# Block widths, ring places, early adds and a few extra products at the start of a one-core graph layer

## The diff under test

The first blocks are 224, 256 and 320 columns wide instead of 192, 256 and 352; three blocks together are 800 columns both times, and all others stay 352. VectorE now sums the second half of the last chunk in the first four blocks instead of three, and the constants, which are loaded when k reaches EARLY, are loaded one block later. The places of the first 14 chunks in the ring come from a table, the later ones from seven fixed places of 11 units. An add stands five chunks behind its products for the chunks 0, 1, 2, 5, 8 and 9, where before it did for every added chunk below 8; so those of 4 and 6 move back by one chunk, and those of 8 and 9 forward by one. Ahead of the first block's products TensorE multiplies 16 times squares of the first chunk with themselves; the first real product starts the banks anew.

```diff
--- before.py
+++ after.py
@@ -22,8 +22,16 @@
 PARTS = CHUNKS + 1
 CUTS = (0, 2, 5)
 WIDE = 352
-WIDTHS = [192, 256] + [WIDE] * 22
-EARLY = 3
+WIDTHS = [224, 256, 320] + [WIDE] * 21
+EARLY = 4
+
+
+FIRST_PLACES = (0, 7, 14, 21, 31, 40, 49, 58, 68, 0, 11, 23, 33, 44)
+PLACES, PHASE = 7, 5
+
+SOONER = (0, 1, 2, 5, 8, 9)
+WARM = 4
+WARM_AFTER = 2
 FAST = 2
 EPS = 1e-5
 
@@ -74,20 +82,18 @@
         return chunk_of(n) % 2
 
 
-
     PLACE, OVER = [], []
-    cursor = 0
     for n in range(SEQ + CHUNKS):
-        size = TILES * (WIDTHS[n // CHUNKS] if n < SEQ else WIDE)
-        if cursor + size > RING:
-            cursor = 0
-        below = [m for m in range(n) if PLACE[m][0] < cursor + size and cursor < PLACE[m][1]]
+        wide = WIDTHS[n // CHUNKS] // SQ if n < SEQ else MOST
+        g = FIRST_PLACES[n] if n < len(FIRST_PLACES) else (n - len(FIRST_PLACES) + PHASE) % PLACES * MOST
+        a, b = (v * TILES * SQ for v in (g, g + wide))
+        assert b <= RING
+        below = [m for m in range(n) if PLACE[m][0] < b and a < PLACE[m][1]]
         OVER.append(max(below) if below else None)
-        PLACE.append((cursor, cursor + size))
-        cursor += size
+        PLACE.append((a, b))
 
     def adds_after(n):
-        return [m for m in range(SEQ - CHUNKS) if is_added(m) and m + (5 if m < 2 * CHUNKS else 6) == n]
+        return [m for m in range(SEQ - CHUNKS) if is_added(m) and m + (5 if m in SOONER else 6) == n]
 
     SUMS = [g * (PARTS - 1 if k < EARLY else PARTS) for k, g in enumerate(GROUPS)]
     SUMS_BEFORE = [sum(SUMS[:k]) for k in range(BLOCKS + 1)]
@@ -379,6 +385,15 @@
                     mm = nc.tensor.matmul(aggw_ps[u][:, b * D:b * D + D], agg[:, s, rows], w_sb, start=True, stop=True)
                 mm.then_inc(aggw_done, 1)
 
+
+
+            pe.wait_ge(summed, SUMS_BEFORE[0] + (CHUNKS - 1) * GROUPS[0] + WARM_AFTER)
+            for i in range(WARM):
+                for q in range(QUARTERS):
+                    strip = slice(SQ * q, SQ * q + SQ)
+                    nc.tensor.matmul(bank[0][:, q, :], chunk_store(0)[strip, 0, 0:D], chunk_store(0)[strip, :, 0:SQ],
+                                     start=True, stop=True, skip_group_check=True)
+
             for n in range(SEQ - CHUNKS + 1):
                 if not continues(n) and n >= 2:
                     m = max(m for m in range(n) if side_of(m) == side_of(n))
```

## What the kernel has to compute

```python
# N = 8192, D = 128, everything in float32; adj is symmetric in its pattern, not in its values
deg = jnp.sum(adj, axis=0) + 1.0            # column sums
dinv = deg ** (-0.5)
adj_ = dinv[:, None] * adj * dinv[None, :]
support = input @ weight
out = adj_ @ support + input @ self_weight + bias
out = jax.nn.relu(out) + input
mu = jnp.mean(out, axis=-1, keepdims=True)
var = jnp.mean((out - mu) ** 2, axis=-1, keepdims=True)
return (out - mu) * jax.lax.rsqrt(var + LN_EPS) * ln_gamma + ln_beta
```

## Where the time went without the edit

| what | us |
|---|---|
| median of 3 runs (lowest, highest) | 1000.79 (999.38, 1001.2) |
| the profiled execution's own time | 997.51 |
| span of its trace | 995.7 |
| TensorE busy (matmuls) | 922.8 |
| of that the products of adj, L353, 8192 instructions | 888.9 |
| VectorE, ScalarE, GpSimd busy | 827.7, 720.6, 235.0 |
| idle time of TensorE that ended at a scaled x (L287), 3 times, longest | 42.3, 30.7 |

### Its profile

One profiled execution on the slowest core, in us unless ns is written; L12 is line 12 of the kernel. 1 busy time (PEld: TensorE's weight loads), 2 busy tenths in 40 slices (PEclk: granted clock), 3 DMA queues, 4 the chain that ended last, 5 costly groups with the idle time before them and its releaser, 6 DMA issues.

```text
span 995.7 us, 21516 instructions
## 1 busy us (share of the span) xinstructions
PE 922.8 (93%) x8448; PEld 450.5 (45%) x8448; DVE 827.7 (83%) x720; ACT 720.6 (72%) x2607; POOL 235.0 (24%) x442
## 2 busy tenths in 40 slices
PE   0777999999999999999999999999999999999971
PEld 0333444444444444444444444444444444445551
DVE  6999988798788798798798798798798797866687
ACT  5565978877777787787787777877878878741564
POOL 0223033022022022022121121120220230230677
PEclk9988999999999999999999999999999999999995
DMA  9999999989999889999899999999999999999112
GB/s 287 336 362 363 355 303 351 322 311 351 316 316 351 302 327 344 311 327 333 308 346 326 315 340 321 315 337 326 315 335 320 315 345 317 315 220 177 34 57 81
DMA packets 280902, 299.53 MB, mean 301 GB/s; under 512 B 41104, under 2 KB 278672, under 8 KB 280800
## 3 DMA queue, kind: packets, MB, share of 16 engines
q1 hardware_dynamic: 280640, 297.83, 90.7%
q0 software_dynamic: 160, 0.33, 0.1%
HBM read 293.93 MB, written 4.19 MB: 299 GB/s over the span
## 4 chain that ended last, share of the span: by engine, by line
PE 81%; SPq 8%; DVE 4%; DMA 3%; issue 1%; ACT 1%; POOL 1%; DVEq 0%; ACTq 0%; POOLq 0%
PE bank L353 80%; SPq L214 7%; DMA store<-in_adj_dram 3%; SPq L200 2%; DVE store L548 1%; ACT store L456 1%; PE bank L370 1%; DVE agg L521 1%; PE bank L379 1%; DVE shift L539 1%; DVE agg L490 0%; DVE partial L496 0%; ACT store L448 0%; DVE mean_var L528 0%; DVE store L597 0%
## 5 line engine op out<-in xcount | busy, mean ns | idle before, releaser
L353 PE MATMUL bank<-store,xs 32*128 32x512 f32 x8192 | 888.9, 591 | 45.2 <-POOL xs L287 42.3
L419 ACT ACTIVATE junk<-store 128x512 bf16<-128x512 f32 (+1 forms) x1255 | 666.1, 532 | 207.4 <-DVE store L479 125.2
L479 DVE STREAM_TRANSPOSE store<-store 128x1408 f32<-128x1408 f32 (+2 forms) x384 | 597.8, 1584 | 132.6 <-DMA store<-in_adj_dram 127.3
L353 PEld LDWEIGHTS bank<-store,xs 32*128 32x128 f32 x8192 | 418.4, 186 | 508.8 <-issue 453.9
L419 ACT ACTIVATION_READ_ACCUMULATOR junk<-store 128x1 f32 x1255 | 234.3, 187 | 0.0
L490 DVE TENSOR_TENSOR agg<-agg,bank 128x2048 f32<-128x2048 f32 x65 | 146.3, 2250 | 0.1
L251 POOL TENSOR_TENSOR first_sum<-partial 128x11 f32<-128x11 f32 (+2 forms) x24 | 5.1, 211 | 459.3 <-ACT junk L419 459.3
L287 POOL TENSOR_TENSOR xs<-xs,dinv 128x256 f32<-128x256 f32 (+3 forms) x72 | 67.3, 948 | 5.3
L281 POOL TENSOR_TENSOR dinv<-degree,minus_half 128x2 f32<-128x2 f32 (+3 forms) x48 | 59.1, 1232 | 1.9
L261 POOL TENSOR_TENSOR row_sum<-partial 128x11 f32<-128x11 f32 (+2 forms) x24 | 5.0, 208 | 226.9 <-ACT junk L419 214.7
L456 ACT ACTIVATE store<-store,shift,rstd 128x128 f32<-128x128 f32 x64 | 26.4, 482 | 26.4 <-DVE shift L539 26.4
(11 more groups left out here) (31 smaller groups left out, 121.1 us busy)
## 6 DMA issues: line engine op xcount, KB each, us to landing
store<-in_adj_dram SPq DMA_DIRECT2D x352, 704.0 KB, 7.8
xs<-in_x_dram SPq DMA_DIRECT2D x88, 176.0 KB, 3.5
store<-in_adj_dram SPq DMA_DIRECT2D x16, 512.0 KB, 8.8
store<-in_adj_dram SPq DMA_DIRECT2D x16, 384.0 KB, 7.1
store<-in_x_dram SPq DMA_DIRECT2D x16, 256.0 KB, 6.0
out_dram<-store SPq DMA_DIRECT2D x16, 256.0 KB, 2.3
xs<-in_x_dram SPq DMA_DIRECT2D x4, 128.0 KB, 6.9
xs<-in_x_dram SPq DMA_DIRECT2D x4, 96.0 KB, 5.5
```

Of the source, the lines that this page charges most:

```text
L353: mm = nc.tensor.matmul(to[:, q, :], xs[strip, k % 2, g, :], tiles[strip, :, SQ * g:SQ * g + SQ], start=g == 0 and not continues(n), stop= ...
L419: nc.scalar.activation(junk[:, count[0] % 2, 0:size].rearrange("p (t r) -> p t r", r=SQ), chunk_store(n)[:, tiles, SQ * g:SQ * g + SQ], AC ...
L479: nc.vector.transpose(here, here).then_inc(transposed, 1)
```

## A guess before measuring

TensorE was taken to bound the kernel; 3.5 us from four moved groups and 0.4 us from sums made about 4 us, less the loads' shrinking lead, hence 3.5 us in all: 997.3 us, range 995.0 to 1000.3.

## Measured

New time over old: 0.9962, so close to no change.

The kernel after took 996.59 us (median of 6 runs, 995.94 to 997.34), the kernel before 1000.21 us (6 runs, 999.38 to 1001.47): a ratio of 0.9962, 95% interval 0.995 to 0.9974, so 3.6 us or 0.4% faster. The profiled execution after took 995.94 us, with a span of 994.1 us. The profiled execution before, at 997.51 us, was faster than all its timed runs, so a second trace of before (999.12 us) is shown among the experiments.

The account below looks back on a forecast made before the run.

Parts of the forecast that it names:

- four groups of products: Blocks 0 and 1 take four groups more into TensorE's waiting time, four fewer follow block 2's start: 3.5 us go.
- The 0.4 us from shorter sums: Block 2's sum over 320 columns takes about 0.3 us off 3.09, its transpose about 0.15 off 1.65.
- Block 3 was ready: Block 3, needed some 4 us sooner, just follows: the half moved to VectorE takes about 4 us off ScalarE's queue.
- the microsecond allowed for: Loads may not follow: TensorE's lead, with 0.32 us already waited at 163.68, may shrink by a microsecond or so.
- The extra products: Ahead of block 0: they warm only that block, whose end isn't binding, and give little.
- The feared slower end: Block 1 starts about 3 us later, block 2's last load slips 6 us: about 1003.5 us; chance of slower 0.08.

## Review

### Why the prediction held

The forecast was 997.3 us, faster, because four groups of products move ahead of block 2's start; measured were 996.59 us. The mechanism was right. That the sum came out within a microsecond is in part luck: the widths with their places alone gave 4.7 us, more than forecast, and the other parts together took about 1 us back, which the forecast had only in part.

**The main cause, the work that moves, is shown.** The new widths with their places, and nothing else of the change, took 995.39 us against 1000.06; all the other parts on the old widths took 1001.40 against 1000.29. TensorE waits for block 2 in either kernel: its first scaled rows are there at 95.48 us before and at 95.52 after. From that point the kernel before has 352 + 21 x 352 columns to multiply, the one after 320 + 21 x 352. Four groups (32 columns in each of four chunks) of 0.86 us are 3.4 us; the forecast had 3.5. The traces show just that: from a trace of before that took 999.12 us to the one with the widths and places alone, the last stage's first products move from 908.46 to 905.10 us. The other 1.3 of the 4.7 us stay open. The moved groups now run in block 0, ahead of waits that TensorE had anyway: with the widths alone the wait ahead of block 1 is 2.90 us where it was 5.15.

**The 0.4 us from shorter sums didn't come.** The forecast added them because block 2's last transpose and sum get shorter. The 320-wide sum took 2.82 us instead of 3.09 and a transpose 1.51 instead of 1.65, but after the change two adds (78.68 to 83.3 us) stand ahead of the last transposes, which run 83.24 to 88.92 us. Before, the last one ended at 88.60 us.

**Block 3 was ready; what the fourth early block is worth is open.** The forecast had VectorE's half of block 3's sums as what lets block 3 follow, taking about 4 us off ScalarE's queue. The first scaled rows did come 3.3 us sooner (129.67 instead of 132.93 us; with the widths and places alone 132.86). With the old split of the sums TensorE waited only 0.66 us for block 3, but it also came to block 3 later there: near 133.2 us (134.92 less 16 matmuls of 0.1073 us), where after the change it came near 131.3 us (97.0 and 320 matmuls). So the early sums were needed to keep that lead, and the lead was then partly lost in the waits of the next paragraph. The extra sum also has a price: with the adds back at their old places it stands in front of the add of chunk 9, TensorE waits 3.32 us, and the kernel takes 1002.87 us. By that timeline, moving the adds of 8 and 9 forward is what pays for the fourth early block; no run moved these two adds alone. What they bring together wasn't resolved: the whole change with the constants put back took 994.38 us, the widths and places alone 995.39, with overlapping intervals.

**The loads took back more than the microsecond allowed for, by a route not forecast.** In the forecast TensorE's lead over the loads shrinks "by a microsecond or so". After the change TensorE waited 1.16 and 1.69 us for adds that stood behind late pieces (landing waits of 4.25 and 1.66 us ahead of the first add, 2.14 us ahead of the second). The step that was missed: raising the number of early blocks also moves the load of the constants, from 137 to 170 us, into the loads of block 5. With the constants back after block 3 those two waits became one of 0.65 us and the time 994.38 us, 2.2 us less; all five of its runs lie below all six of the whole change, though the intervals of the two ratios overlap. The Trainium skill, "DMA: Bandwidth & Descriptors", in "Queues, rings and completion order", says that each DMA engine takes turns between the queues that have work, packet by packet; the late pieces agree with that, and no run here shows the turns themselves.

**The extra products give little, as forecast.** The forecast had them warm only block 0, whose end isn't binding. Block 0's 224 matmuls took 24.63 us with them and 26.34 without, 1.7 us less. The wait ahead of block 1 grew from 2.90 to 4.47 us instead, and block 1 starts at 58.77 instead of 58.81 us. Behind that longer wait the granted clock was at half (0.50 from 58 to 64 us). No run took the extra products out alone.

**The feared slower end didn't open.** The forecast's strongest way to a slower end was that block 1 starts 3 us later, its chunks free the ring later, and block 2's last load slips by 6 us. Block 1 started at 58.77 us; before, at 58.39 and 58.22. Block 0 holds a sixth more columns, but a piece of 448 KB landed at the same pace as one of 384 KB, 1.20 us.

**One thing cost little that looked dear.** The wait of 5.34 us inside block 1, made by moving the add of chunk 4 back, ends at 80.98 us, before block 2 can start. Block 1's end then comes 1.5 us late: block 2 began near 97.0 us, at the full clock. Before, it began at 95.5 us at half the clock (0.50 up to 98 us), and its first 616 matmuls took 67.83 us where 0.1073 us each make 66.1. That comes to nearly the same. It is worked out from the traces; the run with the old adds moved the add of chunk 9 too and can't show it.

**The table of places carries the widths.** With the places of before in its stead, laid one behind another by a running cursor, the whole change takes 1020.11 us, since the loads of chunks 14 and 16 to 21 then wait for the products of a later chunk, and TensorE for late adds (waits of 5.70 and 7.52 us). With the table these loads wait for the same chunks as in the kernel before.

### What to carry to other kernels

When the busiest engine waits for a known event at the start, ask how much work is left behind that event, not how long the waits are: widening the blocks ahead of it and narrowing the one behind it moves work into time that was idle. Check each part of such a change alone: here the widths with their ring places gave 4.7 us and the rest together cost about 1. A program constant that drives two things (here, who sums and when the constants load) should be split before it is raised.

### What the runs showed of the hardware

**Rows of 768 and of 896 bytes landed at one pace, and so did rows of 1280 and of 1408.** In the second trace of before, a block 0 piece of 384 KB (rows of 768 bytes) is transposed as it lands, one every 1.2 us; after the change twelve pieces of 448 KB (rows of 896 bytes) took 14.39 us, 1.20 us each. From 8 to 20 us the loads moved 326 GB/s before and 379 after. VectorE, before again and after:

```profile
17.73 0.98 DVE L479 STREAM_TRANSPOSE store<-store 128x768 f32<-128x768 f32 x1 [0.20 <-DMA store<-in_adj_dram]
18.93 0.98 DVE L479 STREAM_TRANSPOSE store<-store 128x768 f32<-128x768 f32 x1 [0.22 <-DMA store<-in_adj_dram]
```

```profile
7.90 14.39 DVE L494 STREAM_TRANSPOSE store<-store 128x896 f32<-128x896 f32 x12
```

In the same way 512 KB pieces (rows of 1024 bytes) came every 1.50 us (26.13, 27.63, 29.14 us after), 640 KB pieces (rows of 1280 bytes) every 1.80 us (64.49, 66.29, 68.11 us after), and those of 704 KB (1408 bytes) every 1.81 us (189.14, 190.95, 192.75, 194.56 us with the widths and places alone). The Trainium skill, "DMA: Bandwidth & Descriptors", in "How a descriptor splits into AXI transactions", splits an aligned row into transactions of 256 bytes and a leftover, in beats of 32 bytes, by which, as an estimate, 896 bytes would cost a sixth more beats than 768; these paces don't follow the beats. The five paces lie near 0.30 us times 4, 4, 5, 6 and 6, which is one more than the whole parts of 256 bytes in a row; that is an estimate from these paces alone, and what sets them wasn't tried.

**The clock was at half behind some of the waits.** The views by stretch (length; busy time and count of TensorE, weight loads, VectorE, ScalarE, GpSimd; granted clock; DMA share; GB/s) of the kernel after, where block 1 follows a wait of 4.47 us:

```profile
58.00:60.00 2.00, 1.23 (x8) 0.72 (x12) 2.00 (x3) 0.00 (x0) 1.89 (x2) 0.50 1.07 362
60.00:62.00 2.00, 2.00 (x14) 0.84 (x12) 2.00 (x3) 0.00 (x0) 1.61 (x3) 0.50 1.07 364
```

and with the widths and places alone, where the wait was 2.90 us:

```profile
58.00:60.00 2.00, 1.19 (x12) 0.72 (x16) 2.00 (x3) 0.00 (x0) 1.86 (x2) 1.00 1.07 364
60.00:62.00 2.00, 1.82 (x20) 0.56 (x16) 2.00 (x3) 0.00 (x0) 1.65 (x3) 1.00 1.07 364
```

0.50 is 1.2 GHz, 1.00 is 2.4. The length of the wait alone doesn't decide: in the run with everything but the widths the clock fell behind a wait of 1.88 us that ended at 47.51 us.

```profile
48.00:50.00 2.00, 2.00 (x16) 0.95 (x12) 2.00 (x3) 2.00 (x7) 0.00 (x0) 0.60 1.24 203
```

The Trainium skill, "TensorE: Matmul & The Clock Gate", in "What's actually happening", has the throttled clock as the default that activity releases; after the wait of 4.47 us the column goes from 0.50 to 1.00 by 68 us while TensorE works on, which agrees. Ahead of the first products and at their start the column reads 1.00 as well, though with the widths and places alone it shows 12 matmuls from 30 to 32 us and 24 from 38 to 40; that early it doesn't show the clock. A half clock makes a short wait dearer than it looks: in the run with the adds as before, the clock was granted at 0.61 and 0.54 from 126 to 130 us, behind the wait of 3.32 us, and the 608 matmuls behind it took 67.22 us where 0.1073 us each make 65.2; by this estimate that wait cost about 5.3 us and not 3.3.
